# Dense graph: the next window's limits are loaded between the halves of a group, and the dense matrix is summed by nine additions

## The edit

In `each_window` the work of a group is called once for each half, and between the halves the engine loads and unpacks the limits of the next window into a second pair of registers; after the group loop these are moved into the first pair. This holds for POOL, DVE, PE and ACT. The bodies of the four work functions are otherwise the same. In `gcn` the one reduction over ten tiles becomes nine additions of 125x1250, each waiting for the one before, and PE waits for the ninth.

```diff
--- before.py
+++ after.py
@@ -448,8 +448,8 @@
 
         def bounds(eng, name):
 
-            pair = [eng.alloc_register(name + n) for n in ("_first", "_end")]
-            set_bounds(eng, pair, 0)
+            pair = [eng.alloc_register(name + n) for n in ("_first", "_end", "_next_first", "_next_end")]
+            set_bounds(eng, pair[0:2], 0)
             return pair
 
         def set_bounds(eng, pair, w):
@@ -460,9 +460,13 @@
         def each_window(eng, w, pair, begun, work):
 
             with eng.Fori(eng.snap(pair[0], min_val=0, max_val=NC_E - 1), eng.snap(pair[1], min_val=1, max_val=NC_E), GR) as ch:
-                work(ch, count(eng, begun))
+                for h in range(2):
+                    work(ch, count(eng, begun), h)
+                    if h == 0:
+                        set_bounds(eng, pair[2:], w + 1)
                 eng.reg_add(begun, begun, 1)
-            set_bounds(eng, pair, w + 1)
+            for r, ahead in zip(pair[0:2], pair[2:]):
+                eng.reg_mov(r, ahead)
 
         def pairs(x):
 
@@ -484,14 +488,13 @@
             begun = counter(pool, "begun_pool")
             pair = bounds(pool, "bounds_pool")
 
-            def fetch(ch, at):
-                for h in range(2):
-                    chunks = bass.ds(ch + h * HALF_GR, HALF_GR)
-                    pool.wait_ge(hot_dve, at * 2 + (h + 1))
-                    nc.gpsimd.tensor_copy(mine[:, h, :, :, :],
-                                          edge[:, 0:3, chunks].unsqueeze(3).broadcast_to([EPC, 3, HALF_GR, 2])).then_inc(copied, 1)
-                    nc.gpsimd.tensor_copy(key[:, h, :, :],
-                                          edge[:, 4, chunks].unsqueeze(2).broadcast_to([EPC, HALF_GR, 2])).then_inc(copied, 1)
+            def fetch(ch, at, h):
+                chunks = bass.ds(ch + h * HALF_GR, HALF_GR)
+                pool.wait_ge(hot_dve, at * 2 + (h + 1))
+                nc.gpsimd.tensor_copy(mine[:, h, :, :, :],
+                                      edge[:, 0:3, chunks].unsqueeze(3).broadcast_to([EPC, 3, HALF_GR, 2])).then_inc(copied, 1)
+                nc.gpsimd.tensor_copy(key[:, h, :, :],
+                                      edge[:, 4, chunks].unsqueeze(2).broadcast_to([EPC, HALF_GR, 2])).then_inc(copied, 1)
 
             with pool.Fori(0, NWIN) as w:
                 each_window(pool, w, pair, begun, fetch)
@@ -505,21 +508,20 @@
             shifts = counter(dve, "shifts")
             dve.sem_inc(moved, 1)
 
-            def one_hots(ch, at):
-                for h in range(2):
-                    dve.wait_ge(copied, at * 4 + (2 * h + 2))
-                    dve.wait_ge(used, at * 2 + (h + 1))
-                    one = pairs(A[:, h, 3, :, :])
-                    nc.vector.tensor_tensor(one, for_each_chunk(lo_iota[:], 64), pair_for_all(mine[:, h, 0], 64),
-                                            ALU.is_equal).then_inc(hot_one, 1)
-                    if h == 0:
-                        dve.wait_ge(moved, dve.snap(shifts, min_val=0, max_val=NWIN) + 1)
-                    nc.vector.tensor_tensor(pairs(G[:, h, :, :]), for_each_chunk(key_iota[:].rearrange("p a w -> p (a w)"), T * WIN // 2),
-                                            pair_for_all(key[:, h], T * WIN // 2), ALU.is_equal).then_inc(hot_key, 1)
-                    dve.wait_ge(hot_one, at * 2 + (h + 1))
-                    for p in range(2):
-                        last = nc.vector.tensor_tensor(pairs(A[:, h, p, :, :]), one, pair_for_all(mine[:, h, 1 + p], 64), ALU.mult)
-                    last.then_inc(hot_dve, 1)
+            def one_hots(ch, at, h):
+                dve.wait_ge(copied, at * 4 + (2 * h + 2))
+                dve.wait_ge(used, at * 2 + (h + 1))
+                one = pairs(A[:, h, 3, :, :])
+                nc.vector.tensor_tensor(one, for_each_chunk(lo_iota[:], 64), pair_for_all(mine[:, h, 0], 64),
+                                        ALU.is_equal).then_inc(hot_one, 1)
+                if h == 0:
+                    dve.wait_ge(moved, dve.snap(shifts, min_val=0, max_val=NWIN) + 1)
+                nc.vector.tensor_tensor(pairs(G[:, h, :, :]), for_each_chunk(key_iota[:].rearrange("p a w -> p (a w)"), T * WIN // 2),
+                                        pair_for_all(key[:, h], T * WIN // 2), ALU.is_equal).then_inc(hot_key, 1)
+                dve.wait_ge(hot_one, at * 2 + (h + 1))
+                for p in range(2):
+                    last = nc.vector.tensor_tensor(pairs(A[:, h, p, :, :]), one, pair_for_all(mine[:, h, 1 + p], 64), ALU.mult)
+                last.then_inc(hot_dve, 1)
 
             with dve.Fori(0, NWIN) as w:
                 each_window(dve, w, pair, begun, one_hots)
@@ -544,16 +546,15 @@
             def windows(bank):
                 sums = ps[:, bank, :]
 
-                def accumulate(ch, at):
-                    for h in range(2):
-                        pe.wait_ge(hot_dve, at * 2 + (h + 3))
-                        pe.wait_ge(hot_act, at * 2 + (h + 2))
-                        for g in range(HALF_GR):
-                            for i in range(4):
-                                off = 256 * (i == 3)
-                                last = nc.tensor.matmul(sums[:, off:off + T * WIN], A[:, h, i, g, :], G[:, h, g, :],
-                                                        start=False, stop=True, skip_group_check=True)
-                        last.then_inc(used, 1)
+                def accumulate(ch, at, h):
+                    pe.wait_ge(hot_dve, at * 2 + (h + 3))
+                    pe.wait_ge(hot_act, at * 2 + (h + 2))
+                    for g in range(HALF_GR):
+                        for i in range(4):
+                            off = 256 * (i == 3)
+                            last = nc.tensor.matmul(sums[:, off:off + T * WIN], A[:, h, i, g, :], G[:, h, g, :],
+                                                    start=False, stop=True, skip_group_check=True)
+                    last.then_inc(used, 1)
                 return accumulate
 
             with pe.Fori(0, NWIN // 2) as w2:
@@ -577,16 +578,16 @@
             begun = counter(act, "begun_act")
             pair = bounds(act, "bounds_act")
 
-            def last_part(ch, at):
-                act.wait_ge(hot_act, at * 2 + 1)
-                nc.scalar.activation(act_edges[:], edge[:, 3, bass.ds(ch, GR)], ACT.Copy).then_inc(copied_act, 1)
-                act.wait_ge(copied_act, at + 1)
-                for h in range(2):
-                    act.wait_ge(hot_one, at * 2 + (h + 1))
-                    for g in range(HALF_GR):
-                        n = h * HALF_GR + g
-                        last = nc.scalar.activation(A[:, h, 2, g, :], A[:, h, 3, g, :], ACT.Copy, scale=act_edges[:, n:n + 1])
-                    last.then_inc(hot_act, 1)
+            def last_part(ch, at, h):
+                if h == 0:
+                    act.wait_ge(hot_act, at * 2 + 1)
+                    nc.scalar.activation(act_edges[:], edge[:, 3, bass.ds(ch, GR)], ACT.Copy).then_inc(copied_act, 1)
+                    act.wait_ge(copied_act, at + 1)
+                act.wait_ge(hot_one, at * 2 + (h + 1))
+                for g in range(HALF_GR):
+                    n = h * HALF_GR + g
+                    last = nc.scalar.activation(A[:, h, 2, g, :], A[:, h, 3, g, :], ACT.Copy, scale=act_edges[:, n:n + 1])
+                last.then_inc(hot_act, 1)
 
             def last_parts(w):
                 each_window(act, w, pair, begun, last_part)
@@ -698,7 +699,7 @@
                 last = nc.tensor.matmul(hw_bank(t), RT[:, t * NT:(t + 1) * NT], wr[:], start=False, stop=True)
                 last.then_inc(hw_done, 1)
                 if t == 5:
-                    pe.wait_ge(part_deg, 1)
+                    pe.wait_ge(part_deg, T - 1)
                     for i in range(T):
                         last = nc.tensor.matmul(ps[:NT, 4, i:i + 1], S[:, i * NT:(i + 1) * NT], ones[:NT, 0:1],
                                                 start=True, stop=True)
@@ -784,7 +785,10 @@
                                                ident[:NT, :NT], ALU.add)
             last.then_inc(self_loop, 1)
             dve.wait_ge(self_loop, 1)
-            nc.vector.tensor_reduce(S, MT[:].rearrange("p a d -> p d a"), AX.X, ALU.add).then_inc(part_deg, 1)
+            nc.vector.tensor_tensor(S, MT[:, 0, :], MT[:, 1, :], ALU.add).then_inc(part_deg, 1)
+            for t in range(2, T):
+                dve.wait_ge(part_deg, t - 1)
+                nc.vector.tensor_tensor(S, S, MT[:, t, :], ALU.add).then_inc(part_deg, 1)
             dve.wait_ge(std_done, 1)
             nc.vector.reciprocal(dinv, dinv).then_inc(dinv_done, 1)
             dve.wait_ge(low["w2_in"], 48)
```

## The program it belongs to

```python
def _gcn(x, W, b, row, col, ew):
    x = x @ W
    n = x.shape[0]
    deg = jax.ops.segment_sum(ew, col, num_segments=n) + 1.0
    dinv = jax.lax.rsqrt(deg)
    norm = dinv[row] * ew * dinv[col]
    agg = jax.ops.segment_sum(norm[:, None] * x[row], col, num_segments=n)
    return agg + (dinv * dinv)[:, None] * x + b
h = jax.nn.relu(x @ Wd + bd) @ Wu + bu + x
h = jax.nn.relu(_gcn(h, W1, b1, row, col, edge_weight))
h = _gcn(h, W2, b2, row, col, edge_weight)
```

## Where the time went without the edit

| what | value |
|---|---|
| median of 3 runs | 1658.66 us |
| the profiled execution's own time | 1658.27 us |
| its span in the profile | 1657.0 us |
| PE busy, share of the span | 1418.6 us, 86% |
| DVE busy | 1000.9 us, 60% |
| ACT busy | 593.2 us, 36% |
| 40 us of the window loop (100 to 140 us): PE, DVE, ACT busy | 36.08, 35.22, 32.25 us |
| granted TensorE clock, 100 to 140 us and 256 to 290 us | 1.00 and 0.85 of full speed |
| ACT idle ahead of the first group of the loop (50.56 us), put down to issue | 1.50 us |
| DVE operation of L1528, two operands of 125x1250 f32, mean | 1834 ns |

### Profiler output for the unedited kernel

How to read it: one execution, slowest core, us unless ns; L and a number is a source line. 1 busy time by engine, 2 the same in 40 slices (tenths; PEclk the granted TensorE clock), 3 DMA queues, 4 the chain that set the end, 5 groups by cost and what they waited for, 6 DMA issues and landing times. The chain is left out here.

```text
span 1657.0 us, 24811 instructions
## 1 busy us (share of the span) xinstructions
PE 1418.6 (86%) x8462; PEld 1106.4 (67%) x8463; DVE 1000.9 (60%) x1843; ACT 593.2 (36%) x1308; POOL 267.3 (16%) x352
## 2 busy tenths in 40 slices
PE   5899898999496479718889869999969999999997
PEld 3677776865242245418888745555548998999997
DVE  7688887257511559999999955522144563364254
ACT  4687881003410351126777741300032222232132
POOL 0222220400110000004232314000013412111200
PEclk8999998999799669959999979999989999999999
DMA  6000001133599614101212011000021001000011
GB/s 159 1 0 0 0 0 58 48 107 123 175 366 392 204 48 95 42 1 31 62 32 61 1 67 22 24 1 1 0 50 58 11 20 39 20 20 16 23 48 47
DMA packets 78373, 102.46 MB, mean 62 GB/s; under 512 B 33898, under 2 KB 58599, under 8 KB 77167
## 3 DMA queue, kind: packets, MB, share of 16 engines
q1 hardware_dynamic: 76242, 93.14, 18.6%
q0 software_dynamic: 1280, 6.29, 1.0%
q10 hardware_dynamic: 770, 1.92, 0.4%
HBM read 90.33 MB, written 11.01 MB: 61 GB/s over the span
## 5 line engine op out<-in xcount | busy, mean ns | idle before, releaser
L1596 PE MATMUL ps<-B,gat_room 125*125 125x97 f32 x1280 | 159.3, 287 | 74.2 <-DVE gat_room L1528 48.4
L1596 PEld LDWEIGHTS ps<-B,gat_room 125*125 125x125 f32 x1280 | 153.7, 201 | 79.8 <-DVE gat_room L1528 48.5
L554 PE MATMUL ps<-gat_room,expert_w 125*128 125x250 bf16 x1600 | 182.5, 272 | 21.8 <-ACT expert_w L588 21.8
L554 PEld LDWEIGHTS ps<-gat_room,expert_w 125*128 125x128 bf16 x1600 | 152.8, 98 | 45.7 <-ACT expert_w L588 29.4
L1318 DVE CUSTOM_DVE_ANT_0 g_spare<-g_srow,MN 125x1250 bf16<-125x1250 f32 x90 | 138.1, 1534 | 22.1 <-DMA g_srow<-ald 15.2
L588 ACT ACTIVATE expert_w<-expert_w,g_act_edges 125x128 bf16<-125x128 bf16 x400 | 127.7, 390 | 41.1 <-DVE expert_w L513 41.0
L1517 DVE SCALAR_TENSOR_TENSOR gat_room<-ps,g_scol,g_ab 125x1250 f32<-125x1250 f32 x64 | 95.6, 1505 | 12.8 <-issue 9.4
L1978 POOL CAST a_wh<-a_raw 128x768 fp32r<-128x768 f32 x24 | 19.8, 825 | 456.1 <-PE ps L2008 228.0
L1586 POOL TENSOR_TENSOR gat_room<-gat_room,g_srow 125x1250 f32<-125x1250 f32 x24 | 61.2, 2549 | 156.9 <-ACT gat_room L1630 156.9
L1509 PE MATMUL ps<-gat_room,A 128*125 128x384 f32 x240 | 80.3, 499 | 0.0
L1509 PE MATMUL ps<-gat_room,B 128*125 128x384 f32 x240 | 79.4, 495 | 0.0
(11 more groups left out here) (378 smaller groups left out, 3119.8 us busy)
## 6 DMA issues: line engine op xcount, KB each, us to landing
expert_w<-in_L_ffn_wi_dram SPq DMA_DIRECT2D x10, 1152.0 KB, 9.3
g_ab<-abd SPq DMA_DIRECT2D x9, 1093.8 KB
arena<-in_L_ffn_wo_dram SPq DMA_DIRECT2D x8, 1152.0 KB, 13.1
gat_room<-in_L_ffn_wi_dram SPq DMA_DIRECT2D x6, 1152.0 KB, 12.8
expert_w<-in_L_ffn_wo_dram SPq DMA_DIRECT2D x6, 1152.0 KB, 13.9
g_srow<-ald SPq DMA_DIRECT2D x9, 546.9 KB
A<-in_L_gnn_W_dram SPq DMA_DIRECT2D x12, 384.0 KB, 6.4
gat_room<-in_L_gnn_W_dram SPq DMA_DIRECT2D x4, 1152.0 KB, 12.2
```

Source lines behind the costliest of these rows:

```text
L554: last = nc.tensor.matmul(sums[:, off:off + T * WIN], A[:, h, i, g, :], G[:, h, g, :], start=False, stop=True, skip_group_check=True)
L1596: last = nc.tensor.matmul(ps[:NT, bank, at:at + C + 1], P[i % PR][:, t * NT:(t + 1) * NT], hx[:, s, h, :], start=(s == 0 and t % GO == 0), ...
```

## A guess before measuring

The prediction took TensorE, the busiest engine in both changed stretches, to set the end. It took 6 us off the window loop and 8 us off the reduction, 14 us in sum: 1644.7 us, given as 1645 us (1636 to 1653).

## On the chip

The kernel now needs 1.1% less time.

The changed kernel takes 1641.43 us (median of 4, 1638.80 to 1642.91) against 1658.08 us before (median of 4): a ratio of 0.9894, 95% interval 0.9881 to 0.9906, some 17 us less. Forecast were 1645 us in a range of 1636 to 1653 us.

A forecast was written before the change was run, and what follows sets the result against it.

The forecast's parts named there:

- the sum of the dense matrix: Start of the convolution: nine additions replacing the 23.45 us reduction would save 8 us in all.
- the case without a gain in the loop: Window loop: load hidden before and after the change, so only the 8 us remain, 1650.5 us; no chance of its own.
- VectorE's sequencer: Window loop: it issues VectorE's next first half late, 0.33 us; moving the load should remove some 0.1 to 0.2 us.
- 0.12 us a window, 6 us in all: Window loop: saving taken from moving the load of the limits, 0.12 us for each of 50 windows.
- a ring: Window loop, 3.99 us a window: TensorE's first half, then VectorE's next first half, then ScalarE, which releases TensorE.
- The floor that the forecast named: Window loop: a window cannot go below TensorE's own work of about 3.8 us.
- the wait of 5.0 us: Start of the convolution: TensorE stands 5.00 us for the reduction; all of it would go.
- the slow twelve matmuls: Behind TensorE's wait for the reduction: they take 5.16 us instead of 2.85 us at half clock; 2.3 us would go.
- the column sums: Start of the convolution: about 0.7 us of them would go.
- the bound of 16.5 us: Nine additions at 1.83 us each take 16.5 us, ending at 273.6, before TensorE arrives at 275.6.
- The strongest counter-case: Window loop: load not hidden mid-group, every second half some 0.4 us later, costing 20 us, 1670 us; any slowdown had 0.09.

## Afterwards

### Why the prediction was right, and where its sizes were off

The forecast was 1645 us (1636 to 1653), the measured time 1641.4 us, 0.9894 of the time before (0.9881 to 0.9906). Direction and both mechanisms held. That the sum came so close is in part luck: the loop gave more than was forecast (10.5 us of the trace, forecast 6), and the sum of the dense matrix less (alone 2 to 7 us of the whole time, forecast 8). (A slip beside it: 1658.66 us less 8 is 1650.7 us, not the 1650.5 us of the case without a gain in the loop.)

**The main cause: VectorE's sequencer.** The forecast said that in the window loop VectorE starts a group late because its sequencer (the part that issues an engine's instructions) loads the limits, issues the shift of the keys, branches, and only then issues the next operation. That was right. With the load moved on VectorE alone (and the nine additions) the kernel takes 1641.7 us, the changed kernel's time; with it moved on the three other engines and left on VectorE it takes 1653.3 us, and the loop is as long as before (200.2 against 200.6 us). A second load behind each group lengthens a window by 0.84 us, the price of one load. Behind a group it is exposed in this way: VectorE's last two products run for 0.75 us, so a load of 0.84 us uses up all the time for which the sequencer could have been ahead, the shift is issued just when it can start (it stands idle for 0.03 us with one load and for 0.86 us with two), and the 0.67 us of counting and branching behind it follow in the open. With the load between the halves VectorE's work there covers it, and the sequencer reaches the end of the window ahead of the engine. The window falls from 3.99 to 3.77 us. The profile names GpSimd's copy as what released VectorE, before and after; GpSimd's copy for that half had been done at 103.35 us, 1.32 us before VectorE started, and the two mirrored kernels show that it was not it.

The Trainium skill, "Perfetto Trace Analysis", section "DVE / Act Engine Instruction (TENSOR_ADD, Activation, etc)", describes the sequencer as free to decode the next instruction once it has pushed one into the wait queue, with an execution queue behind it. By that rule a register load costs nothing while enough work is queued; the runs agree: the second load behind a group added 0.84 us to a window, and the one load between the halves leaves VectorE starting as soon as its buffer is free.

**The step that was mis-sized: 0.12 us a window, 6 us in all.** What closes the loop is a ring: TensorE's first half gives back a buffer, VectorE fills it again, ScalarE finishes it, and TensorE starts the next window. The forecast put the end of TensorE's first half at 104.34 us (half of 3.60 us), saw 0.33 us from there to VectorE's start (104.67) and took about a third of it. The runs gave 0.22 us a window and 10.5 us in the loop (200.6 to 190.0 us; the kernel with the load moved and the old reduction took 10 us less as a whole, 7 to 13 us). Both numbers of the step were off. The half ends later: its sixteen products take 1.89 us where a trace shows them by themselves, so it ended at 104.43, and VectorE was 0.24 us late, not 0.33. And nearly all of that went: after the change the half ends at 103.84 (101.95 + 1.89) and VectorE starts at 103.87. The traces' own times of the semaphore that gives the buffer back say the same: 104.44 to VectorE's start at 104.67 before, 103.85 to 103.87 after. So what closes the ring now is that buffer: 1.89 us of TensorE, 0.03, VectorE's and ScalarE's 1.80 us (103.87 to 105.67), 0.05. That the sequencer is no longer in it is shown by the kernel with two loads between the halves, where the buffer is free early: the next group follows the shift after 0.13 us instead of 0.45 us. The floor that the forecast named, about 3.8 us of TensorE's own work, was not one: a window takes 3.77 us, and TensorE still stands for 0.17 us in it.

**The sum of the dense matrix.** The forecast said: the wait of 5.0 us goes, the slow twelve matmuls give 2.3 us, the column sums 0.7 us. Measured in the changed kernel's trace: 5.06, 2.34 and 2.02 us. The column sums were the mis-sized term; they had run at half clock as the matmuls behind them had (granted clock 0.50 from 279.3 to 289.5 us; 4.22 us to the next product, now 2.20 us). That nine additions would be ready in time was right: they take 13.4 us, less than the bound of 16.5 us, and TensorE came 5 us later.

**What was not foreseen: part of it does not arrive.** With the nine additions alone the kernel is 2 to 7 us faster (ratio 0.9973, 0.9959 to 0.9987), where the head of the convolution (its first product to the first product with the dense matrix) became 7.8 us shorter in that trace and 6.1 to 9.4 us in the five kernels with the additions. From the first product of the convolution to the end it took 1401.0 to 1401.9 us in the three kernels with the reduction, and 1394.8, 1395.0, 1395.1 (the changed kernel), 1396.5 and 1398.3 us in the five with the additions. One reason is shown: the clock falls behind the column sums even without a wait. In the trace of the additions alone the twelve matmuls took 4.11 us, in three other kernels with the additions 4.35, 4.10 and 5.46 us, and only in the changed kernel's trace 2.83 us, so the 2.3 us are not got every time. A second part lies between the first product with the dense matrix and the expert stage: that stretch (to the first product of L1158, a line of the expert stage) took 166.8 to 167.0 us in the three kernels with the reduction, and 166.9, 167.3, 168.0, 168.7 (the changed kernel) and 170.1 us in the five with the nine additions. In it the clock was at its lower level for 27.3 us in each of the three and for 30.7 us in each of the five. As one of the five lost no time by it, what sets the cost is open, and no kernel was run on it.

**The strongest counter-case** was that the load is not hidden in the middle and costs 0.4 us a window, ending at 1670 us. One load is hidden; two are not (+0.48 us a window, 1665.4 us). Of two loads, 1.68 us, 0.83 us stood bare, so some 0.85 us was covered there: one load, and hardly more.

### What to carry to other kernels

A register load costs an engine its look-ahead: put it where the engine has queued work at least as long, and ahead of a stretch in which the sequencer has more to do (loop ends), not behind it. To find whether an engine's sequencer is late, load a second time in the same place and see whether the window grows by the whole load (0.84 us behind the group) or by less (0.48 us between the halves); and move the load on one engine at a time, since here only the one in the ring counted. The end of a run of matmuls is better read from the row of the run than taken as a share of a longer one: half of 3.60 us was 1.89 us. A gain from the granted clock should be booked at a part only, as the clock can fall again where nothing is waited for.

### What the runs showed of the hardware

- A register load from SBUF with its division and remainder took VectorE's sequencer 0.84 us (the window from 3.99 to 4.83 us), of which the load's own row is 0.30 us. From the start of the last operation of a window to the next group's first, over the end of one register loop and the start of the next, it took 0.67 us.
- The granted clock fell to its lower level (1.2 of 2.4 GHz) not only in the 5.0 us wait (at 279.3 us) but also, in the traces of four kernels of five that used nine additions, at twenty matmuls with one column each that followed full work with no wait: 1.2 to 1.5 us behind their end in three, during them in the fourth. With the additions alone the stretch of 4 us behind them had 0.67 of full speed. Why the changed kernel's trace has no such fall is open.
- The reduction over ten tiles read 12,500 elements a partition in 23.45 us, 1.88 ns each, with a step of 1250 elements between neighbours; nine additions over the same data wrote 11,250 elements in 13.4 us, 1.19 ns each. The Trainium skill, "VectorE: DVE Perf Modes", section "The perf-mode tier table (the rule you actually need)", puts both at its slowest mode for f32, by which about the same cost for each element would be expected; the trace doesn't agree, and the measurement decides. Whether it is the step that makes the reduction slower was not tried.
